# Rows of x for one tile in six groups: fetched one by one by SyncE instead of gathered by GpSimd

### Which function is being tuned?

```python
# x: 100000 x 64; src, dst: 25000 edges, sorted by dst (T = 196 tiles of 128 edges)
edge_index = stack([src, dst])
Wh  = x @ W + b
sim = dot(Wh[src], Wh[dst]) / max(|Wh[src]| * |Wh[dst]|, eps)
base = edge_weight * softplus(d0 * edge_weight_n2 + d1) * (src != dst)
prop = segment_sum(base * sim(+ and -) * Wh[dst], src)
x1 = layernorm(x + scale * (c0 * prop_pos + c1 * prop_neg + c2 * Wh))
m  = silu(silu(concat(x1[src], x1[dst], edge_attr) @ We1.T + be1) @ We2.T + be2)
agg = segment_sum(m, src)
out = layernorm(x1 + silu(concat(x1, agg) @ Wn1.T + bn1) @ Wn2.T + bn2)
```

### What does the change do?

In the seven groups 9, 15, 21, 27, 33, 39 and 45 GpSimd no longer gathers the rows of x for the first of the four tiles. SyncE fetches these rows instead: for each of the 128 rows it reads the source number from the tile src_at in SBUF into a register and issues a DMA of one row (256 B) from x into one of two new tiles xs. The 128 rows are spread over six groups before the one that uses them, in twelve parts of 10 or 11, two parts for each group: one between the first load of xd and the store of sums, one between the store and the second load. One body ahead of the group that uses it, SyncE waits for the whole tile and copies it by one DMA from xs into xg. TensorE and ScalarE wait for the counts that belong to this. SyncE also waits, ahead of phase A, until src_at is set.

```diff
         par_work = sb("par_work", [P, 8])
         warm = sb("warm", [1, 1])
         zero_col = sb("zero_col", [P, 1])
+        xs = [sb(f"xs{q}", [P, F]) for q in range(2)]
         cs = sb("cs", [P, 3])
 
         src_i = sb("src_i", [P, T], I32)
...
         def back(i):
 
             return bass.ds(i * -G + (GROUPS - 1) * G, G)
+
+
+
+        OWN_FIRST, OWN_EVERY = 9, 6
+        OWN = range(OWN_FIRST, GROUPS, OWN_EVERY)
+
+        def gathered(i):
+
+            return sum(16 * (2 * G - (n in OWN)) for n in range(i % 3, i + 1, 3))
 
 
         PIECES = ((0, FULL // 16 * 16, T), (FULL // 16 * 16, FULL, T), (FULL, P, REST))
...
                 if n in LOADS_FIRST:
                     store_rows(ROUNDS - len(LOADS_FIRST) + LOADS_FIRST.index(n))
 
+            def fetch_rows(i, half):
+
+                m = (i + OWN_EVERY + 1 - OWN_FIRST) // OWN_EVERY
+                if 0 <= m < len(OWN):
+                    n = (i + OWN_EVERY + 1 - OWN_FIRST) % OWN_EVERY * 2 + half
+                    for p in range(n * P // (2 * OWN_EVERY), (n + 1) * P // (2 * OWN_EVERY)):
+                        t = OWN[m] * G
+                        at = sp.value_load(src_at[p:p + 1, t:t + 1], min_val=0, max_val=N - 1)
+                        sp.dma_start(xs[m % 2][p:p + 1, :], x[bass.ds(at, 1), :]).then_inc(xs_in, 16)
+
+            def place_rows(i):
+
+                if i in OWN:
+                    m = OWN.index(i)
+                    sp.wait_ge(xs_in, 16 * P * (m + 1))
+                    sp.wait_ge(a_xt_ps, i - 2)
+                    sp.dma_start(xg[i % 3][:, 0, ROW:ROW + F], xs[m % 2][:, :]).then_inc(a_own, 16)
+
             def body_a(i, r, h, k):
                 q = r % 2
                 steps = STEPS[i]
                 load(k, steps[0])
+                place_rows(i + 1)
+                fetch_rows(i, 0)
                 if live(i - 3):
                     wait(sp, a_sum, i - 3 + 1)
                     sp.dma_start(prop[bass.ds((i - 3) * (G * P), G * P), :].rearrange("(g p) f -> p g f", p=P),
                                  sm[(r + 1) % 4][:, :, :]).then_inc(a_lin[(r + 1) % 4], 16)
+                fetch_rows(i, 1)
                 if len(steps) > 1:
                     load(k, steps[1])
 
...
                                  prop[bass.ds(i * -(G * P) + (GROUPS - 1) * (G * P), G * P), :]
                                  .rearrange("(g p) f -> p g f", p=P)).then_inc(b_pl[q], 16)
 
+            sp.wait_ge(at_set, 1)
             straight(GROUPS, body_a, 4)
             for k in range(4):
                 sp.wait_ge(a_lin[k], 16 * len(range(k, GROUPS, 4)))
...
                     wait(pool, a_edge, i - 2)
                     for n in range(i, i + 3 if i == 0 else i if i < 3 else i + 1):
                         for j, t in enumerate(tiles(n)):
+                            if n in OWN and j == 0:
+                                continue
                             gather(xg[n % 3][:, j, ROW:ROW + F], x, src_at[:, t:t + 1], a_xg[n % 3])
                     if i == 0:
                         for k in range(RING):
...
                 q = r % 2
                 steps = STEPS[i]
                 if live(i):
-                    wait(pe, a_xg[i % 3], (i // 3 + 1) * (32 * G))
+                    wait(pe, a_xg[i % 3], gathered(i))
+                    if i in OWN:
+                        wait(pe, a_own, 16 * (OWN.index(i) + 1))
                     wait(pe, a_xt, i)
                     wait(pe, hd_set, chunk_no(k, steps[0], 3))
                     for j in range(G):
...
                     wait(act, a_xt_ps, i + 1)
                     wait(act, a_wh_ps, i * 2)
                     nc.scalar.copy(xt[0][:, :], p_t[:, :]).then_inc(a_xt, 1)
-                    wait(act, a_xg[i % 3], (i // 3 + 1) * (32 * G))
+                    wait(act, a_xg[i % 3], gathered(i))
                     nc.scalar.copy(edge[:, grp(i), :], xg[i % 3][:, :, 0:EF + 1])
                     nc.scalar.copy(dst_at[:, grp(i)], xg[i % 3][:, :, EF + 1].bitcast(I32)).then_inc(a_edge, 1)
                 dense_sq(k, steps[0])
```

More of the change, by code:

```diff
@@ L252, in gnn @@
         p_ef = p_e[:, 0:P]
-        src_pad = sem("src_pad"); dst_pad = sem("dst_pad"); zero_col_set = sem("zero_col_set"); pads_set = sem("pads_set"); zero_set = sem("zero_set"); consts_set = sem("consts_set")
+        xs_in = sem("xs_in"); a_own = sem("a_own"); src_pad = sem("src_pad"); dst_pad = sem("dst_pad"); zero_col_set = sem("zero_col_set"); pads_set = sem("pads_set"); zero_set = sem("zero_set"); consts_set = sem("consts_set")
         src_in = sem("src_in"); edges_in = sem("edges_in"); params_in = sem("params_in")
```

### What does the profiler show before the change?

One profiled execution on the slowest core, in us unless ns is written; L12 is line 12 of the kernel. 1 busy time (PEld: TensorE's weight loads), 2 busy tenths in 40 slices (PEclk: granted clock), 3 DMA queues, 4 the chain that ended last, 5 costly groups with the idle time before them and its releaser, 6 DMA issues. The chain is left out here.

```text
span 1516.1 us, 30329 instructions
## 1 busy us (share of the span) xinstructions
PE 1043.3 (69%) x6217; PEld 787.2 (52%) x6217; DVE 1098.6 (72%) x3674; ACT 724.9 (48%) x1527; POOL 1140.4 (75%) x1187
## 2 busy tenths in 40 slices
PE   0114666788888887887787878637777777877773
PEld 0103545666676666666666766524444444544541
DVE  7676666787878887887777787737777777666662
ACT  4002454565565666655564555314445554344441
POOL 7777777667777777777777777777777777777776
PEclk9999999999999999999999899759999999888786
DMA  8984444333333333333333333221111111111110
GB/s 177 386 330 157 140 147 154 102 102 100 104 99 101 106 104 100 100 105 90 102 103 89 96 99 86 73 53 40 39 39 38 38 41 38 35 38 39 34 27 21
DMA packets 130383, 146.69 MB, mean 97 GB/s; under 512 B 77396, under 2 KB 80097, under 8 KB 130118
## 3 DMA queue, kind: packets, MB, share of 16 engines
q1 hardware_dynamic: 78128, 77.98, 16.7%
q0 software_dynamic: 37632, 41.31, 12.5%
q10 hardware_dynamic: 14486, 25.90, 4.6%
HBM read 65.11 MB, written 80.48 MB: 96 GB/s over the span
## 5 line engine op out<-in xcount | busy, mean ns | idle before, releaser
L464 POOL DMA_INDIRECT out_dram<-sm,out_at x196 | 195.7, 999 | 59.7 <-issue 58.8
L456 POOL DMA_INDIRECT xg<-in_x_dram,src_at x196 | 187.6, 957 | 67.0 <-issue 57.6
L460 POOL DMA_INDIRECT prop_sums<-sm,sum_at x196 | 191.7, 978 | 59.7 <-issue 58.5
L456 POOL DMA_INDIRECT y_all<-in_x_dram,dst_i x196 | 189.5, 967 | 60.9 <-issue 59.4
L456 POOL DMA_INDIRECT xg<-edge_rows,edge_at x196 | 185.1, 944 | 59.7 <-issue 58.5
L581 PE MATMUL p_t<-x1t,wt 128*128 128x512 f32 x196 | 108.4, 635 | 101.3 <-ACT x1t L782 101.3
L456 POOL DMA_INDIRECT xg<-prop_sums,dst_at x148 | 142.8, 965 | 46.7 <-issue 46.1
L672 PE MATMUL p_w<-xt,wt 128*128 128x512 f32 x98 | 73.0, 836 | 86.7 <-ACT xt L911 86.7
L773 ACT ACTIVATE sqd<-p_e 128x512 f32<-128x512 f32 x98 | 58.6, 598 | 145.1 <-PE p_e L547 109.5
L547 PEld LDWEIGHTS p_o<-n_w,hd 128*128 128x128 f32 x784 | 111.0, 205 | 4.5
L547 PEld LDWEIGHTS p_e<-z_w,xdt 128*128 128x128 f32 x784 | 110.1, 203 | 4.2
(11 more groups left out here) (240 smaller groups left out, 2983.1 us busy)
## 6 DMA issues: line engine op xcount, KB each, us to landing
prop_sums<-y_all SPq DMA_DIRECT2D x49, 512.0 KB, 6.4
xd<-in_x_dram SPq DMA_DIRECT2D x98, 256.0 KB
out_dram<-od ACTq DMA_DIRECT2D x98, 256.0 KB
edge_rows<-y_all SPq DMA_DIRECT2D x14, 686.0 KB, 4.3
prop_sorted<-sm SPq DMA_DIRECT2D x49, 128.0 KB
xd<-prop_sorted SPq DMA_DIRECT2D x25, 128.0 KB, 2.2
y_all<-in_x_dram,dst_i POOLq DMA_INDIRECT x196, 3.5
xg<-in_x_dram,src_at POOLq DMA_INDIRECT x196
```

The lines of the kernel that those rows point to most:

```text
L456: nc.gpsimd.indirect_dma_start(to, None, table, bass.IndirectOffsetOnAxis(ap=index, axis=0))\
L460: nc.gpsimd.indirect_dma_start(table, bass.IndirectOffsetOnAxis(ap=index, axis=0), of, None)\
L464: nc.gpsimd.indirect_dma_start(table, bass.IndirectOffsetOnAxis(ap=index, axis=0), of, None, bounds_check=N - 1, oob_is_err=False).then_in ...
```

### How long did it take before?

| what | value |
|---|---|
| time, median of 3 (lowest to highest) | 1517.75 us (1517.45 to 1519.02) |
| the profiled execution: its time | 1518.03 us |
| the profiled execution: its span | 1516.1 us |
| busy over the span: PE, DVE, ACT, POOL | 69%, 72%, 48%, 75% |
| busy from 400 to 600 us (phase A), of 200 us: PE, DVE, ACT, POOL | 164.71, 163.43, 122.31, 151.84 us |
| busy from 1100 to 1300 us (phase B), of 200 us: PE, DVE, ACT, POOL | 148.20, 147.32, 98.36, 152.80 us |
| SyncE from 400 to 950 us: waits for the sums (DVE), for the transposed chunk (PE) | 311.2 us in 38 waits, 191.3 us in 41 waits |

### Did it help?

The edit cost 44.7% of the run time.

The changed kernel takes 2196.95 us (median of 3, 2195.03 to 2198.53) against 1517.75 us before: 1.447 times as long (95% interval 1.444 to 1.450), 679 us more. All of it lies in the stretch in which SyncE fetches rows. They are fetched from 303.6 to 1590.3 us, 1286.7 us for the 42 groups or 30.6 us a group; before, from the first to the 41st store of sums, which belong to these same groups, a group took (897.38 - 319.27) / 40 = 14.5 us. Phase B takes as long as ever: from its first load to the end of the span it is 2195.2 - 1677.8 = 517 us, and before it was 1516.1 - 998.3 = 518 us.

A forecast was written before the change was run, and what follows sets the result against it. The prediction took GpSimd's gathers to set the pace in phase A. Against 8.8 us gained it set 60 us lost to SyncE's rows over 42 groups, and forecast 1570 us, range 1509 to 1800 us.

The forecast's parts named there:

- What sets the pace, and the gain: Phase A: GpSimd sets the pace; taking seven gathers off it gains 7 x 1.25 = 8.8 us if nothing else becomes later.
- The mechanism: SyncE in phase A: row reads and issues make it nearly or fully busy, delaying loads of xd; slower, chance 0.53.
- the price of a row: On SyncE: one register read plus one DMA issue costs 0.6 to 0.9 us, 13 to 19 us a group.
- a few tenths: On SyncE: assumed microseconds for one register read, which nothing in the profile showed, added to a 0.41 to 0.58 us issue.
- from the price of a row to the time: Between store and next xd load: at 0.7 us a row, two-chunk groups lengthen some 2 us, others more; 60 us over 42.
- 5 us of free time there: Between store and next load of xd: some 5 us free for 10.7 rows, or 0.5 us a row.
- The way to the other side: Row on SyncE under 0.5 us, loads land in time, most of seven gathers gained: 1511 us; chance of faster 0.36.

### Why was the prediction right in direction and wrong in size?

**What sets the pace, and the gain.** The prediction took GpSimd for the engine that sets the pace in phase A and seven gathers at 1.25 us for a gain of 8.8 us. The runs agree: with the row DMAs kept but their row numbers fixed, so that no register is read, the kernel took 1509.68 us, 9.0 us less than the kernel before beside it.

**The mechanism.** It said, with a chance of 0.53 for slower, that SyncE would become nearly or fully busy, and that the loads of dense chunks, which SyncE issues behind the rows, would come late. That is the main cause of the result: TensorE waits 642.4 us for these loads in 42 waits, as many as there are groups with fetches, and none before; the kernel is 679 us longer. The waits follow SyncE's time. With the register reads kept and the small DMAs left out there were 104.2 us of them, and the kernel took 1617.37 us; with the small DMAs kept and the reads left out there were none. In the changed kernel a load issued at 945.14 us fed its transposes at 948.16 us, 3.02 us later, behind a wait of 15.28 us. So it is SyncE's own time for reading a row number and issuing a DMA, not the traffic of the small DMAs, that slows the kernel.

**The first step that failed: the price of a row.** The prediction put it at 0.6 to 0.9 us, from issues of 0.41 to 0.58 us at the kernel's start and a read of "a few tenths". A row costs 1.26 us. The DMA was not priced too low: it takes 0.31 us with a fixed row and 0.41 us with one from a register. The read was: 0.62 us with its two range checks. And the sum left out what the two cost each other: in turn with reads the row costs 0.23 us more than with all reads of a part ahead of its DMAs (1.03 us a row, 1979.22 us in place of 2196.95 us).

The Trainium skill, page "Runtime: NRT & Kernel Launch", section "Instruction fetch mechanics", gives about 200 ns for each register that the runtime's own instructions load from HBM, over an uncached round trip. No run here shows such a load. The 0.62 us measured here, for a read from SBUF together with two checks, is three times that.

**The second step that failed: from the price of a row to the time.** The prediction counted only the 10.7 rows between the store and the next load, against 5 us of free time there, and came to 60 us. (Its own 2 us or more for each of 42 groups would have been 84 us or more.) This was the wrong account once SyncE is full: with the measured 1.26 us a row it gives 10.7 x 1.26 - 5 = 8.5 us a group, some 360 us, half of what was lost. With all rows moved ahead of the store the time stayed (2205.78 us), though the load then follows the store by 0.52 us. What counts is SyncE's total for a group: 21.3 x 1.26 = 26.8 us of rows and 3.8 us of stores, loads and waits for a chunk make 30.6 us, in place of the 14.5 us from store to store before. (The 16 us that the prediction took for a group was one with two chunks; groups with one are shorter.) Over 42 groups that is 42 x (30.6 - 14.5) = 676 us, near the 679 us measured. By the same account the prediction's 0.6 to 0.9 us would have given 16.6 to 23.0 us a group, up to some 360 us more, so its range up to 1800 us was too narrow for its own price as well.

**The way to the other side.** It was named as a row under 0.5 us. By the account above the limit is (14.5 - 3.8) / 21.3 = 0.50 us. That the two agree is partly luck, as the prediction took its limit from the free time ahead of one load. The kernel with fixed rows, at 0.31 us a row, lies under it and gained 9.0 us; the one with reads alone, at 0.62 us, lies over it and lost 99 us; no price between them was tried with as many rows. The change is far above it.

The waits of 642.4 us fall 37 us short of the loss of 679 us. From 300 us to the start of phase B, TensorE was busy 651.1 us in place of 550.5 us, 100 us more for about as many matmuls, and its idle time outside these waits was 63 us less, which together make the 37 us. Which of its other waits shrank because of the new one was not taken apart.

### What carries over to other kernels?

An engine that looks idle has only the part of a round of the loop that its own instructions leave free: add up all its instructions for a round, reads of registers and issues included, and compare the sum with the round, before work is moved to it. Beyond that limit every microsecond is paid nearly in full by whatever else the engine issues in order, here the loads that feed TensorE, and moving the work within the round did not help. If row numbers must be read into registers, read several ahead and then issue their DMAs: the order alone was worth 218 us here, though the kernel stayed 458 us slower than before the change.

### What did the runs show of the hardware that was not expected?

The price of a read and a DMA is not the sum of the two measured apart: 0.62 us for a read and 0.31 us for a DMA with a fixed row make 0.93 us, in turn they take 1.26 us.

A DMA of one 256-byte row occupies SyncE for much of the time that a large one does: 0.26 us for its instruction in the change, against 0.37 us for a load of 256 KB. The Trainium skill, page "DMA: Bandwidth & Descriptors", section "Issuing engines are not separate DMA queues", says that issuing from several engines saves only the sequencer's time to start a DMA, "which is usually small relative to the DMA itself". The trace agrees for one row, whose DMA takes 0.26 us to issue and 2.4 us to land. But the landings overlap, while reads and issues follow one another on SyncE, 1.26 us a row, and it is their sum that the kernel waits for.

TensorE's granted clock fell in the stretch in which it waits. The trace's stretches (busy us of PE, PEld, DVE, ACT and POOL with their counts, then granted clock, DMA share and GB/s), first of the kernel before:

```profile
600.00:900.00 300.00, 238.78 (x1612) 198.40 (x1611) 232.03 (x842) 174.39 (x363) 227.79 (x238) 0.97 0.36 99
```

and of the changed kernel:

```profile
600.00:900.00 300.00, 134.51 (x788) 107.61 (x788) 113.22 (x414) 85.35 (x176) 113.39 (x118) 0.71 0.18 49
```

A mean of 0.71 lies between the two levels of 2.4 and 1.2 GHz. Four transposes right after a wait of 15.28 us for a load took 1.09 us, and the same four with no such wait, 10 us later, 0.60 us. The Trainium skill, page "TensorE: Matmul & The Clock Gate", section "What's actually happening", says that the throttled state is the default and that activity releases it; the trace agrees, with 1.09 us behind the wait. So a starved TensorE also works more slowly: it was busy 1143.2 us in the changed kernel and 1043.3 us before, for the same 6217 matmuls.
